# A selective scan with five instead of six of its sixteen C products on VectorE, and an eleventh TensorE input built by scaling and turning

### What is the reference?

```python
# B = 4 images, K = 4 directions, Di = 512 channels, N = 16 states, L = 1024 places
dt = softplus(einsum("bkrl,kdr->bkdl", dts, w_dt) + b_dt)
A = -exp(A_log)
def step(h, inp):                       # over L
    x_l, dt_l, B_l, C_l = inp
    da = exp(dt_l[..., None] * A)
    h = da * h + (dt_l * x_l)[..., None] * B_l[:, :, None, :]
    y = einsum("bkdn,bkn->bkd", h, C_l)
    return h, y
_, ys = scan(step, h0, (xs, dt, Bs, Cs))
ys = ys + Ds * xs
```

### What does the change do?

`VN` goes from six units (2, 5, 7, 10, 13, 15) to five (2, 5, 8, 11, 14), so `GN` has eleven. The table still has entries for ten of them (`TN`). The input of the eleventh, unit 12, is made differently: ScalarE scales the turned u by B, place by place along the partitions, in eight activations of 128x128, one in each of the steps 2 to 9 of the group, and TensorE transposes the eight blocks into the ring tile.

```diff
 
 
 
+
     KORDER = (0, 2, 1, 3)
     IMG = 16
     NG = B * IMG
     NK = NG // DB
     NU = NG * NST
     TB = L // P
-    VN = (2, 5, 7, 10, 13, 15)
+    VN = (2, 5, 8, 11, 14)
     GN = tuple(n for n in range(NST) if n not in VN)
-    NV, NGN = len(VN), len(GN)
+    SN = (12,)
+    TN = tuple(n for n in GN if n not in SN)
+    NV, NGN, NS, NT = len(VN), len(GN), len(SN), len(TN)
+    AHEAD = 10
     CRING, SRC, DAS, DBXS, HS, HCS, TILES3 = 4, 6, 2, 2, 3, 4, 3
     MEMBER = 64
     ROWS = MEMBER + 2 * NST + R
@@ -463,7 +467,8 @@
         ident = sb("ident", [P, P])
         xdbl = sb("xdbl", [ROWS, L])
         bt = sb("bt", [P, 2, TB, NST])
-        table = sb("table", [P, NGN, TB, P])
+        table = sb("table", [P, NT, TB, P])
+        su = sb("su", [P, NS, TB, P])
         dt = sb("dt", [P, 2, L])
         dtx = sb("dtx", [P, 2, L])
         ut = sb("ut", [P, 2, TB, P])
@@ -484,6 +489,7 @@
                                                  sem("b_turned"), sem("tables"))
         s_dtp, s_ab, s_rl, s_e, s_ln = sem("dt_pre"), sem("dt_abs"), sem("dt_relu"), sem("dt_exp"), sem("dt_ln")
         s_dt, s_dtx, s_utp, s_ut = sem("dt"), sem("dtx"), sem("u_turn_psum"), sem("u_turned")
+        s_su = sem("u_scaled")
         s_da, s_db, s_fl, s_h, s_ns = sem("da"), sem("dbx_by_gpsimd"), sem("dbx_by_tensor"), sem("scanned"), sem("nsum")
         s_hv, s_hg = sem("hc_by_vector"), sem("hc_by_gpsimd")
         s_dra, s_drd = sem("drained_by_scalar"), sem("drained_by_vector")
@@ -671,14 +677,21 @@
 
             def inputs(U):
                 g, n = unit(U)
-                r = GN.index(n)
-                pe.wait_ge(s_ut, g + 1)
-                pe.wait_ge(s_tab, g // DB * NGN + r + 1)
-                wait_tile(pe, "x", U)
                 out = tile("x", U)
-                for t in range(TB):
-                    mm = pe.matmul(out[:, t * P:(t + 1) * P], ut[:, g % 2, t, :], table[:, r, t, :],
-                                   start=True, stop=True)
+                if n in SN:
+                    s = SN.index(n)
+                    pe.wait_ge(s_su, NS * g + s + 1)
+                    wait_tile(pe, "x", U)
+                    for t in range(TB):
+                        mm = pe.transpose(out[:, t * P:(t + 1) * P], su[:, s, t, :], ident[:])
+                else:
+                    r = TN.index(n)
+                    pe.wait_ge(s_ut, g + 1)
+                    pe.wait_ge(s_tab, g // DB * NT + r + 1)
+                    wait_tile(pe, "x", U)
+                    for t in range(TB):
+                        mm = pe.matmul(out[:, t * P:(t + 1) * P], ut[:, g % 2, t, :], table[:, r, t, :],
+                                       start=True, stop=True)
                 mm.then_inc(s_fl, 1)
 
             def skip_term(g):
@@ -749,13 +762,13 @@
             def bt_copy(kq):
                 act.wait_ge(s_btp, kq + 1)
                 if kq >= 2:
-                    act.wait_ge(s_tab, NGN * (kq - 1))
+                    act.wait_ge(s_tab, NT * (kq - 1))
                 act.activation(bt[:, kq % 2].rearrange("p t n -> p (t n)"), tile("bt", kq)[:, 0:TB * NST],
                                ACT.Copy).then_inc(s_bt, 1)
 
             def table_op(kq, o):
                 r, t = o // TB, o % TB
-                n = GN[r]
+                n = TN[r]
                 if t == 0:
                     act.wait_ge(s_bt, kq + 1)
                     if kq > 0:
@@ -806,6 +819,18 @@
                         act.wait_ge(s_h, NST * q + GN[m] + 1)
                     out = da[:, r % DAS, :]
                 act.activation(out, dt[:, g % 2, :], ACT.Exp, scale=nega[:, k, c, n:n + 1]).then_inc(s_da, 1)
+
+            def scaled(g, s, t):
+                n = SN[s]
+                if t == 0:
+                    act.wait_ge(s_ut, g + 1)
+                    act.wait_ge(s_bt, g // DB + 1)
+                    if g > 0:
+                        act.wait_ge(s_fl, grank((g - 1) * NST + n) + 1)
+                op = act.activation(su[:, s, t, :], ut[:, g % 2, t, :], ACT.Identity,
+                                    scale=bt[:, g // DB % 2, t, n:n + 1])
+                if t == TB - 1:
+                    op.then_inc(s_su, 1)
 
             def drain(g):
                 _, _, c = info(g)
@@ -847,14 +872,17 @@
                             xdbl_copy(g // PAIR + 1, XP_AT.index(n - 2))
                         if n == BT_AT + 1:
                             bt_copy(g // DB + 1)
-                if U < NGN - 4:
+                for s in range(NS):
+                    if 0 <= n - SN[s] + AHEAD < TB:
+                        scaled(g, s, n - SN[s] + AHEAD)
+                if U < NT - 4:
                     for o in range((4 + U) * TB, (5 + U) * TB):
                         table_op(0, o)
 
                 if U >= 3 * NST:
                     kq, step = divmod(U + NST - TAB_AT, DB * NST)
                     if kq < NK and step < TAB_SPAN:
-                        for o in range(step * NGN * TB // TAB_SPAN, (step + 1) * NGN * TB // TAB_SPAN):
+                        for o in range(step * NT * TB // TAB_SPAN, (step + 1) * NT * TB // TAB_SPAN):
                             table_op(kq, o)
 
         @block.gpsimd
```

### What does the profiler show before the change?

How to read it: one execution, slowest core, us unless ns; L and a number is a source line. 1 busy time by engine, 2 the same in 40 slices (tenths; PEclk the granted TensorE clock), 3 DMA queues, 4 the chain that set the end, 5 groups by cost and what they waited for, 6 DMA issues and landing times. The chain is left out here.

```text
span 5011.7 us, 75695 instructions
## 1 busy us (share of the span) xinstructions
PE 4096.9 (82%) x28496; PEld 3636.0 (73%) x28496; DVE 3690.9 (74%) x3354; ACT 2779.7 (55%) x4330; POOL 3043.4 (61%) x1455
## 2 busy tenths in 40 slices
PE   8778888888888888888888888567999973499994
PEld 4367777777777777777787777456888863499994
DVE  5679999999999999999999999732333342266663
ACT  5567566566567657656656656243444441266562
POOL 0079889989999999999998999400000002533435
PEclk9999999999999999999999999777999985699996
DMA  2456566567666666766656656533000031455453
GB/s 110 183 207 221 195 238 224 195 228 231 207 223 227 222 213 225 240 202 227 234 198 222 238 197 202 206 134 143 5 9 8 5 93 45 155 186 193 177 190 107
DMA packets 260390, 872.84 MB, mean 174 GB/s; under 512 B 28026, under 2 KB 65922, under 8 KB 251122
## 3 DMA queue, kind: packets, MB, share of 16 engines
q1 hardware_dynamic: 242418, 764.59, 44.5%
q0 software_dynamic: 17664, 104.12, 5.8%
HBM read 778.42 MB, written 90.18 MB: 173 GB/s over the span
## 5 line engine op out<-in xcount | busy, mean ns | idle before, releaser
L887 POOL TENSOR_TENSOR sc_hc<-sc_hst,sc_crow 128x1024 f32<-128x1024 f32 x640 | 1507.8, 2364 | 237.5 <-DVE sc_hst L928 212.8
L928 DVE TENSOR_TENSOR_SCAN sc_hst<-sc_da,sc_ring 128x1024 f32<-128x1024 f32 x640 | 1445.0, 2276 | 138.5 <-PE sc_ring L680 72.7
L680 PE MATMUL sc_ring<-sc_table,sc_ut 128*128 128x128 f32 x10240 | 1319.4, 285 | 85.0 <-DVE sc_hst L928 33.8
L700 PE MATMUL sc_yps<-sc_ident,sc_hc 128*128 128x128 f32 x8192 | 1062.5, 279 | 365.9 <-POOL sc_hc L887 365.6
L680 PEld LDWEIGHTS sc_ring<-sc_table,sc_ut 128*128 128x128 f32 x10240 | 1257.4, 200 | 112.7 <-issue 71.9
L700 PEld LDWEIGHTS sc_yps<-sc_ident,sc_hc 128*128 128x128 f32 x8192 | 933.0, 144 | 458.4 <-POOL sc_hc L887 414.1
L808 ACT ACTIVATE sc_da<-sc_dt,sc_nega 128x1024 f32<-128x1024 f32 x640 | 728.3, 1143 | 334.6 <-DVE sc_hst L928 324.5
L880 POOL TENSOR_TENSOR sc_dbx<-sc_dtx,sc_brow 128x1024 f32<-128x1024 f32 x384 | 910.5, 2371 | 0.1
L928 DVE TENSOR_TENSOR_SCAN sc_ring<-sc_ring,sc_dbx 128x1024 f32<-128x1024 f32 x384 | 873.8, 2275 | 17.0 <-POOL sc_dbx L880 15.0
L808 ACT ACTIVATE sc_ring<-sc_dt,sc_nega 128x1024 f32<-128x1024 f32 x384 | 427.5, 1113 | 627.7 <-DVE sc_hst L928 369.9
L936 DVE TENSOR_TENSOR sc_hc<-sc_ring,sc_crow 128x1024 f32<-128x1024 f32 x384 | 470.3, 1225 | 26.9 <-issue 9.0
(11 more groups left out here) (214 smaller groups left out, 4977.6 us busy)
## 6 DMA issues: line engine op xcount, KB each, us to landing
sc_crow<-scratch_rows SPq DMA_DIRECT2D x1024, 512.0 KB, 4.7
sc_brow<-scratch_rows SPq DMA_DIRECT2D x96, 512.0 KB, 6.0
sc_src<-scratch_xc SPq DMA_DIRECT2D x64, 512.0 KB, 5.3
scratch_sorted<-so_zero SPq DMA_DIRECT2D x40, 256.0 KB, 3.9
mo_xr<-scratch_sorted SPq DMA_DIRECT2D x40, 256.0 KB, 8.5
scratch_y<-mo_yo SPq DMA_DIRECT2D x40, 256.0 KB, 8.3
scratch_sz<-fr_sz SPq DMA_DIRECT2D x4, 2048.0 KB, 6.5
scratch_xc<-fr_xco SPq DMA_DIRECT2D x4, 2048.0 KB, 7.5
```

The source lines that it names most:

```text
L680: mm = pe.matmul(out[:, t * P:(t + 1) * P], ut[:, g % 2, t, :], table[:, r, t, :], start=True, stop=True)
L700: mm = pe.matmul(yps[:, t, :], hc[:, U % HCS, t * P:(t + 1) * P], ident[:], start=(n == 0 and k != 0 and t % 4 == 0), stop=(n == NST - 1), ...
L887: pool.tensor_tensor(hc[:, U % HCS, :], hst[:, grank(U) % HS, :], crow[:, U % CRING, :], ALU.mult).then_inc(s_hg, 1)
L928: dve.tensor_tensor_scan(ordered(out), ordered(decay), ordered(inputs), 0.0, ALU.mult, ALU.add).then_inc(s_h, 1)
```

### What were the times without the change?

| what | before |
|---|---|
| median of 3 runs | 5006.11 us (4998.93 to 5010.77) |
| the profiled execution: its time, its span | 5013.47 us, 5011.7 us |
| busy share of the span: PE, PEld, DVE, ACT, POOL | 82%, 73%, 74%, 55%, 61% |
| mean granted TensorE clock | 0.927 |

### Did it help?

Run time went up by 1.3%.

The kernel after takes 5071.89 us (median of 4 runs, 5068.53 to 5075.6) against 5005.95 us before: a ratio of 1.0126 with a 95% interval from 1.0111 to 1.0141. The profiled execution of the kernel after has a span of 5066.7 us against 5011.7.

What follows compares the result with a forecast made beforehand. The prediction took VectorE to set the scan stage's pace, with GpSimd close behind. Of 78 us taken off VectorE, about 40% was to return as waits, leaving 45 us of gain: 4960 us, range 4915 to 5010.

Steps and rivals of the forecast that it cites:

- The relief on VectorE: Scan stage: VectorE loses one product of 1.225 us in each of 64 groups, 78 us in all.
- GpSimd no lighter or heavier: Scan stage: GpSimd gives up an input of 2.371 us and takes a product of 2.364 us.
- about 40% of the 78 us comes back as such waits: Scan stage: VectorE waits for inputs TensorE fills behind GpSimd's products; about 40% returns, leaving 45 us of gain.
- 7 us to spare: Scan stage: TensorE gains about 1 us a group for the transposed input, with some 7 us a group to spare.
- The rival for slower: Group's end: GpSimd products 15, 0, 1 before the drain stall 2 us a group, 128 us, 5056 us; slower's chance 0.15.
- The scaled and turned input: Scan stage: adds 3.1 us a group on ScalarE, which has 16 idle, and about 1 us on TensorE.

### Why was the prediction wrong?

The main cause of the loss is one wait that comes back from group to group, in a place that the new list of units made: TensorE's fill of unit 10 (the making of that unit's input) stands, in TensorE's own order, behind the sum of unit 6's product, and GpSimd makes that product late, because the input of unit 8 and the two operations for the next group stand ahead of it. In 46 of 53 groups, over 2500 us of the stage, TensorE stood 4.1 us for that product, and VectorE then idled 3.2 us on the mean before the scan of unit 10, 148 us in all; before the change, with unit 10 of VectorE's kind, it idled there 14 us in all. With nothing but the fill and the sum exchanged on TensorE, the kernel took 4973.49 us, 0.9922 of the time before, where the change as made has 1.0126; that is two per cent of the whole time in one pair of operations.

**The relief on VectorE was right.** The prediction took 78 us off VectorE at 1.225 us a product. VectorE's busy time fell from 3690.9 to 3617.7 us, 73 us. That this is a gain in time was also right in kind: with five products at units 2, 5, 7, 10 and 14, all else as in the change, the kernel took 4911.8 us, a ratio of 0.9809.

**GpSimd no lighter or heavier was right.** It was busy 3049.4 us against 3043.4.

**The step that failed is "about 40% of the 78 us comes back as such waits".** The prediction named the waits, TensorE filling inputs behind GpSimd's products, and gave them a share of the gain (40% of 78 is 31 us, and its 45 us of gain leave 33), without following one group through the new order. The scan stage ended 51 us later with 73 us less work on VectorE, so about 124 us came back, 1.9 us for each of the 64 groups. A wait behind another engine's order has no tie to the work removed; it has to be worked out from the order. GpSimd's part can be counted from its old prices. In one group of the kernel after, from the end of scan 4 VectorE has five scans and two products until it wants unit 10, 13.5 us from 2012.9 to 2026.4; GpSimd has five operations of 2.37 us until product 6 is done, 11.9 us, and then TensorE has a sum of 0.9 us and a fill of 1.9 us at the granted clock of 1.00. That makes 14.7 us, an estimate of over 1 us too late at that clock.

**TensorE's "7 us to spare" in a group were read as slack, and they were waits in a fixed order.** The fill that stands behind a late product did not use TensorE's idle time before it: in one group TensorE stood 4.10 us, and the fill began after the sum. The Trainium skill, in "TensorE: Matmul & The Clock Gate", Part 2, step by step, says that matmuls stay in program order and that only weight loads are pulled ahead; the trace agrees: the fill's first matmul is at 2026.61, behind the sum that began at 2024.85.

**A second effect was not foreseen: behind the wait TensorE's clock was at half.** After 4.10 us without work, the sum took 1.97 us and the fill 3.62 us at a granted clock of 0.50, and 5.38 us passed from the start of the one to the end of the other. With VectorE's units at 2, 5, 7, 11 and 14, behind a wait of 1.55 us and at a granted clock of 1.00, the same two took 1.09 and 1.95 us, 2.88 us together. It is so in group after group: in 46 of the 53 groups TensorE waited 4.1 us for product 6, and sum and fill then took 4.2 to 5.4 us, 4.8 on the mean; in the seven without that wait they took 2.8 us. So some 2.0 of the 3.2 us that VectorE stood in each of the 46 are, as an estimate from these rows, the slower clock, and the rest is the order. The Trainium skill, in "TensorE: Matmul & The Clock Gate", Part 1, says that the clock gate goes by how busy TensorE has been, with 1.2 and 2.4 GHz as its two rates; these rows agree, with 0.50 behind the wait and 1.00 ahead of it.

**The rival for slower had the right size and the wrong place, which is coincidence.** The prediction's strongest way to slower was the group's end, where the products of units 15, 0 and 1 stand in a row on GpSimd before the drain, which takes the group's sums away; it gave 5056 us. The measured time is near that, but the two kernels with five products that keep this end and move only the middle units took 4911.8 and 4941.73 us, so the loss does not lie in the end.

**The scaled and turned input was rightly held cheap.** With all eleven inputs made by the table instead, the kernel took 5073.24 us, and with six products in the old order and the scaled input it had a ratio of 1.0012 (0.9999 to 1.0025). It neither costs nor gains anything that shows.

What stays open: how the loss divides between order and clock beyond that estimate, since no run changed the clock alone; and what the last 30 us between the units (2, 5, 7, 11, 14) and (2, 5, 7, 10, 14) consist of beyond the waits for TensorE's fills, which were 48.9 us in the first and 10.8 us in the second over 2500 us.

### What carries over to other kernels?

When a change renames which units an engine serves, write out one period of every engine's order with the durations of the rows, and look for an operation that stands behind one that it does not need: a sum of the busy times cannot show it. Where several operations stand in a row on a slow engine, it helped here that the units next to them asked no product of that engine: moving two of the five units took the same idea from 1.3% slower to 1.9% faster. And an operation that need not wait is better put ahead of one that must: that exchange alone took it from 1.3% slower to 0.8% faster.

### What did the runs show of the hardware?

A wait can cost more than its length: behind 4.10 us of idle time TensorE's next two operations took 5.38 us at a granted clock of 0.50, where the same two took 2.88 us at 1.00. The length of the wait is not all that decides: in the run with units (2, 5, 7, 11, 14) a fill that had waited only 0.64 us, soon after the matmuls that make dt, took 3.65 us, at a granted clock of 0.52. What set it there was not tried. And a transposed input is half the price of a multiplied one on TensorE, 1.04 us against 1.95 us for a unit in these rows, and still the kernels with the one and the other at unit 12 took 5071.89 and 5073.24 us: VectorE never stood before scan 12 in either, from 500 to 3000 us.
